# Reciprocal square root in place of Ln and Exp in a clustered-attention block, with a table set of its own

### What does this kernel compute?

```python
h = _layernorm(x) * (1 + ca) + sa
x = x + ga * attn(h)
h = _layernorm(x) * (1 + cb) + sb
x = x + gb * ffn(h)              # routed by argmax, capacity by token order

def attn(h):
    Q = _l2_normalize(layernorm(h) * ln_weight + ln_bias)
    K = _l2_normalize(k_weight)
    s = jnp.clip(jnp.einsum('nh,ih->ni', Q, K), -1.0 + 1e-06, 1.0 - 1e-06)
    B = jnp.power(1.0 - jnp.arccos(s) / jnp.pi, 9)
    X = jnp.einsum('ni,ih->nh', B, q_weight)
    return _l2_normalize(X) + bias
```

### Which lines change?

`r` forms the root with two functions in place of three: Square, then Abs_reciprocal_sqrt with scale -1 and bias 1. That function is in another table set, so each batch loads a third set (`roots`) ahead of its first root and goes back to the others at its arctangents. The two roots of a batch's first half move together behind both powers of the batch before and behind the copy of the second query half.

```diff
+RSQRT = "abs_reciprocal_sqrt_and_small"
...
                 act.activation(t.rearrange("p (a t) -> p a t", a=2), score[:, 2 * p:2 * p + 2, :],
                                ACT.Square).then_inc(sq_done, 1)
                 act.wait_ge(sq_done, n + 1)
-                act.activation(t, t, ACT.Ln, scale=-1.0, bias=1.0).then_inc(ln_done, 1)
-                act.wait_ge(ln_done, n + 1)
-                act.activation(t, t, ACT.Exp, scale=-0.5).then_inc(root_ready, 1)
+                act.activation(t, t, ACT.Abs_reciprocal_sqrt, scale=-1.0, bias=1.0).then_inc(root_ready, 1)
...
                 act.preload_act_table_set(LN_EXP)
+
+            def roots(b):
+
+                if 0 <= b < NB:
+                    act.preload_act_table_set(RSQRT)
...
                 run(e1, b - 1, 0)
                 run(e2, b - 4, 2)
                 run(v, b - 2)
-                run(r, b - 1, 0, 0)
                 run(xs, b - 3, 2)
                 if b == 0:
                     keys_copy()
                 run(ex, b - 4)
                 run(w, b - 2, 0)
                 run(e1, b - 1, 1)
+                run(w, b - 2, 1)
+                roots(b - 1)
+                run(r, b - 1, 0, 0)
                 run(r, b - 1, 0, 1)
-                run(w, b - 2, 1)
                 run(e2, b - 3, 0)
```

More of the change, by code:

```diff
@@ L146, in adaln_block @@
         q_ready, q_turned, q_evac = (sem(n) for n in ("q_ready", "q_turned", "q_evac"))
-        score_ready, sq_done, ln_done, root_ready, tan_ready = (
-            sem(n) for n in ("score_ready", "sq_done", "ln_done", "root_ready", "tan_ready"))
+        score_ready, sq_done, root_ready, tan_ready = (
+            sem(n) for n in ("score_ready", "sq_done", "root_ready", "tan_ready"))
         atan_done, lnp_done, prob_ready = (sem(n) for n in ("atan_done", "lnp_done", "prob_ready"))
```

### What did one profiled run look like?

The page is one execution under the profiler, slowest core; times in us unless marked ns, Lnnn a source line. Parts: engine busy times, 40 slices in busy tenths (PEclk is TensorE's granted clock), DMA queues, the critical chain, the costliest instruction groups (busy, mean ns, idle before and its releaser), DMA issues.

```text
span 187.8 us, 2248 instructions
## 1 busy us (share of the span) xinstructions
PE 108.2 (58%) x554; PEld 74.4 (40%) x554; DVE 157.3 (84%) x558; ACT 127.8 (68%) x176; POOL 116.0 (62%) x149
## 2 busy tenths in 40 slices
PE   0491292827404977720394992289793499776440
PEld 0270140303104927300392770229482249665330
DVE  2699999977899977999999999969698908897764
ACT  3006126699993998999399799979999993531100
POOL 1436676696848299988787934887334608635910
PEclk9997569696975699995589999669999579975555
DMA  5880000000000000000000000000100001100112
GB/s 173 226 314 3 0 0 0 0 0 0 2 2 3 0 0 2 0 0 0 2 0 0 3 0 2 0 0 39 72 3 0 0 0 56 61 2 0 48 63 112
DMA packets 3516, 5.58 MB, mean 30 GB/s; under 512 B 432, under 2 KB 1712, under 8 KB 3504
## 3 DMA queue, kind: packets, MB, share of 16 engines
q1 hardware_dynamic: 2832, 5.11, 7.7%
q10 hardware_dynamic: 672, 0.33, 0.6%
HBM read 3.35 MB, written 2.10 MB: 29 GB/s over the span
## 4 chain that ended last, share of the span: by engine, by line
DVE 48%; POOL 17%; issue 10%; PE 10%; ACT 9%; DMA 3%; SPq 0%; DVEq 0%; POOLq 0%; ACTq 0%
POOL rs L222 8%; DVE bn L471 6%; DVE yc L486 5%; DVE yg L486 5%; DVE x L598 4%; DVE prob L571 4%; PE score L882 3%; PE xps L870 3%; DMA xin<-in_x_dram 3%; DVE st L474 3%; DVE gsq L479 2%; ACT xsq L416 2%; DVE yg L507 2%; DVE ya L486 2%; POOL rs L221 2%
## 5 line engine op out<-in xcount | busy, mean ns | idle before, releaser
L222 POOL TENSOR_TENSOR rs<-rs,minus_half 128x4 f32<-128x4 f32 (+1 forms) x42 | 43.2, 1029 | 3.5
L851 PE MATMUL score<-q_t,k_t 128*128 128x512 f32 x64 | 36.8, 715 | 4.4 <-ACT q_t L373 2.4
L870 PE MATMUL xps<-q_w,prob 128*128 128x128 f32 x240 | 30.4, 288 | 2.6 <-DVE xa L585 2.6
L870 PEld LDWEIGHTS xps<-q_w,prob 128*128 128x128 f32 x240 | 29.8, 205 | 4.6 <-issue 4.6
L836 PE MATMUL turn<-ident,yq 128*128 128x128 f32 x32 | 6.6, 342 | 34.8 <-DVE yq L562 34.8
L851 PEld LDWEIGHTS score<-q_t,k_t 128*128 128x128 f32 x64 | 13.4, 228 | 19.6 <-issue 16.3
L571 DVE SCALAR_TENSOR_TENSOR prob<-root,score 128x1024 f32<-128x1024 f32 x16 | 19.3, 1205 | 2.0 <-ACT root L387 2.0
L382 ACT ACTIVATE root<-score 128x1024 f32<-128x1024 f32 x16 | 16.4, 1024 | 6.7 <-PE score L851 6.6
L836 PEld LDWEIGHTS turn<-ident,yq 128*128 128x128 f32 x32 | 4.2, 170 | 40.3 <-DVE yq L562 40.3
L221 POOL TENSOR_SCALAR rs<-ss 128x4 f32<-128x4 f32 (+1 forms) x17 | 4.0, 237 | 24.9 <-ACT xsq L416 15.4
L486 DVE TENSOR_SCALAR yc<-x,st,rs 128x128 f32<-128x128 f32 x32 | 18.1, 624 | 0.0
(11 more groups left out here) (120 smaller groups left out, 263.8 us busy)
## 6 DMA issues: line engine op xcount, KB each, us to landing
xin<-in_x_dram SPq DMA_DIRECT2D x4, 512.0 KB, 8.9
out_dram<-res SPq DMA_DIRECT2D x8, 256.0 KB, 2.0
k_sb<-in_k_weight_dram ACTq DMA_DIRECT2D x1, 256.0 KB, 3.2
wmod_sb<-in_wmod_dram SPq DMA_DIRECT2D x1, 256.0 KB, 5.9
rows_b<-in_rows_dram SPq DMA_DIRECT2D x1, 256.0 KB, 7.7
q_w<-in_q_weight_dram SPq DMA_DIRECT2D x1, 256.0 KB, 8.7
wmod_sb<-in_wmod_dram SPq DMA_DIRECT2D x1, 128.0 KB, 3.1
wer<-in_weg_dram ACTq DMA_DIRECT2D x1, 68.0 KB, 7.2
```

The lines of the kernel that those rows point to most:

```text
L222: pool.tensor_tensor(dst, dst, minus_half[:, 0:src.shape[1]], ALU.pow).then_inc(signal, 1)
L851: last = pe.matmul(score[:, 2 * p + i, :], k_t[:, k * P:(k + 1) * P], q_t[:, b % 2, h * HT:(h + 1) * HT], start=True, stop=True)
L870: last = pe.matmul(xb[:, j, :], prob[:, b % 2, j0 // HJ, k, t * P:(t + 1) * P], q_w[:, k, :], start=(k == 0), stop=(k == KC - 1))
```

### How fast was the old version?

| | |
|---|---|
| time, median of 3 runs (us) | 188.9 (188.05 to 189.59) |
| span of the profiled execution (us) | 187.8 |
| ScalarE busy in the span | 127.8 us (68%) |
| VectorE busy | 157.3 us (84%) |
| GpSimd busy | 116.0 us (62%) |
| TensorE busy | 108.2 us (58%) |
| VectorE busy in 60 to 90 us, 90 to 120 us | 27.15, 29.37 us |
| ScalarE busy in the same | 28.91, 25.56 us |
| chain that ended last, by engine | DVE 48%, POOL 17%, issue 10%, PE 10%, ACT 9% |
| VectorE's waits for `root` | 2.0 us, 3 times |

### What was predicted before the run?

VectorE was taken to set the pace where the change acts, ScalarE to be on the path in batch 3. Delays 3.5 + 4.7 + 4.7 + 0.3 = 13.2, less about 1.5, gave 11.7 us slower: 200.6 us, range 194.5 to 206.

### Did it help?

Slower: a run takes 10.2% more time than it did.

The changed kernel took 208.19 us (median of 4 runs, 206.71 to 210.24) against 188.48 for the kernel before in the same series: ratio 1.1024, 95% interval 1.0968 to 1.108. It is 19.7 us slower, against 11.7 forecast, and lies outside the range. One of the four executions, that of 210.24 us, is a slow one and is left out of the ratio, but not of the median. The profiled execution took 207.31 us, with a span of 205.6 (before: 187.8), so the trace has 17.8 us of the difference to explain. A span is shorter than the time of its own execution, by 1.7 us here and by about as much in every other execution on record.

What follows compares the result with a forecast made beforehand.

Steps and rivals of the forecast that it cites:

- batch 3 ends near level: Batch 3, ScalarE on the path: root and load add 3.4 us, three exponentials less take 3.2; 0.3 us counted in the sum.
- The waits: VectorE's first product of a batch stands for the late first root: 3.5, 4.7 and 6.7 us in batches 0 to 2.
- the give-back: Some 2 us return in batch 2 as normalizations beside GpSimd get faster; about 1.5 us of VectorE's small waits are swallowed.
- The strongest counter-case, 183 us,: Delayed VectorE work has room later in each batch, so half of ScalarE's 11.8 us come through; faster was given 0.04.

### Why was the prediction right in direction and too small?

The prediction said: the first roots of a batch come behind the copy of the second query half, the ninth powers and a table load; VectorE, which goes in order, stands for them at its first product; some of that comes back; batch 3 ends near level; 200.6 us in all, 11.7 more than before.

**Main cause: the place of the first root in ScalarE's order.** With the new order and the three old functions, without a table load more, the kernel took 208.76 us, as much as with the whole change (208.19; 188.48 before). With the new function, and the first root of each batch put back behind the arctangents, ahead of the powers and the copy, it took 191.14 us, though it loads three more tables than the change. VectorE waited 22.3 us for roots in four waits after the change, 2.0 before.

**The waits, sized rightly.** Forecast for VectorE's first product were 3.5, 4.7 and 6.7 us for batches 0 to 2; VectorE's waits were 3.61, 4.84 and 6.77, and the delay grew by 3.6, 4.6 and 6.7. The times of copy, powers, load, square and root in the kernel before add up to the path, as VectorE's work releases the copy and then waits for what follows it.

**What failed first: the give-back.** The prediction took 2 us back in batch 2, as slow normalizations beside GpSimd would get faster, and 1.5 for small waits of VectorE, 3.5 in all. VectorE's waits at the first products of batches 0 to 2 add up to 15.2 us, and at the last of them the kernel was 14.8 us later: 0.4 us had come back. GpSimd (POOL) before (batch 2), and VectorE's normalization beside it:

```profile
96.56 1.28 POOL L270 TENSOR_TENSOR yg<-yg,rows_b 128x512 f32<-128x512 f32 x1 [0.61 <-DVE yg L486]
97.92 1.28 POOL L271 TENSOR_TENSOR yg<-yg,rows_b 128x512 f32<-128x512 f32 x1
```

```profile
96.34 3.20 DVE L486 TENSOR_SCALAR yc<-x,st,rs 128x128 f32<-128x128 f32 x4
```

and after:

```profile
111.38 1.26 POOL L271 TENSOR_TENSOR yg<-yg,rows_b 128x512 f32<-128x512 f32 x1 [7.50 <-DVE yg L491]
112.72 1.26 POOL L272 TENSOR_TENSOR yg<-yg,rows_b 128x512 f32<-128x512 f32 x1
```

```profile
111.15 3.18 DVE L491 TENSOR_SCALAR yc<-x,st,rs 128x128 f32<-128x128 f32 x4
```

GpSimd's work there is released by VectorE's own `yg`, which stands behind the product that waits. So it stood 7.50 us with VectorE and then ran beside the same four normalizations, 3.18 us for them against 3.20. With one more table load of 1.28 us ahead of the first root of each batch, the distance from first product to first product grew by 1.34, 1.32 and 0.82 us, and the time by 5.4 us: a batch has next to no slack for such a delay.

**What was left out: TensorE's clock.** Between VectorE's first product of batch 2 and the query copy of batch 3 the delay grew by 1.6 us with no wait for a root. TensorE stood 5.65 us after the first score products behind that product, and from 118 to 124 us its granted clock was 0.60, a mix of its levels of 1.2 and 2.4 GHz; in the corresponding stretch before it was 1.00. The score products at its end took 2.88 us, in the kernel before 1.88; after and before:

```profile
117.96 2.15 PE L916 MATMUL zps<-wer_b,y_t 128*128 128x136 f32 x8 [5.65 <-issue]
119.91 1.06 PE L896 MATMUL turn<-ident,yc 128*128 128x128 f32 x4
120.76 2.88 PE L856 MATMUL score<-q_t,k_t 128*128 128x512 f32 x4
```

```profile
103.18 1.17 PE L911 MATMUL zps<-wer_b,y_t 128*128 128x136 f32 x8 [2.40 <-issue]
104.18 0.60 PE L891 MATMUL turn<-ident,yc 128*128 128x128 f32 x4
104.62 1.88 PE L851 MATMUL score<-q_t,k_t 128*128 128x512 f32 x4
```

With eight unread products in the gap the clock there was 1.00 and 1.5 of the 1.6 us were gone. The time did not fall (208.21 against 207.27 us beside it): in batch 3 TensorE now stood 4.27 us ahead of the scores, where it had stood 2.75, its clock fell to 0.76, and the stretch took 14.1 us instead of 11.2. The Trainium skill, "TensorE: Matmul & The Clock Gate", section "HAM oscillation — how this bites in real kernels", describes a kernel in which waits between bursts leave each next burst at the low clock. The trace shows that behind the gap of 5.65 us, but not behind every one: after the 2.73 us that TensorE idled at 149 to 152 us the clock was 1.00, as it had been just before.

**What failed second: batch 3.** The prediction had it end near level (+0.3 us) since ScalarE was on the path with as much work as before. From the query copy to the arctangents' load it took 161.70 - 142.73 = 19.0 us, against 143.04 - 126.36 = 16.7: +2.3 us. The starts, before and after:

```profile
126.36 0.60 ACT L373 ACTIVATE q_t<-turn 128x512 f32<-128x512 f32 x1 [1.20 <-PE turn L836]
143.04 1.28 ACT L391 ACT_TABLE_LOAD   x1
```

```profile
142.73 0.60 ACT L374 ACTIVATE q_t<-turn 128x512 f32<-128x512 f32 x1 [2.70 <-PE turn L841]
161.70 1.28 ACT L390 ACT_TABLE_LOAD   x1
```

The chain of waits after the change goes another way there (start us, us):

```profile
149.44 1.06 ACT root L386
150.52 1.23 DVE prob L576
151.76 0.14 issue
151.89 1.95 PE score L856 x4
153.85 0.93 PE zps L916 x8
154.77 0.44 PE turn L896 x4
155.21 1.72 PE score L856 x4
156.93 3.58 PE xps L875 x32
160.54 1.14 ACT xsq L420 x8
161.70 1.28 ACT L390
```

VectorE's product frees the score bank that TensorE's next scores need, and TensorE goes in order: projections, transposes, more scores and the query-weight products stand behind. The sum of ScalarE's own work was nearly right (its terms, 3.4 more and 3.2 less, leave 0.2, where it took 0.3; ScalarE was busy 16.8 us in the stretch against 16.4), but it was not what bounded the stretch: ScalarE stood idle for 2.1 us of it, 0.2 before.

**The sum.** Forecast 3.5 + 4.7 + 4.7 + 0.3 - 1.5 = 11.7. In the trace 3.6 + 4.6 + 6.7 + 1.6 + 2.3 - 0.9 = 17.9, the span's 17.8 but for rounding. The terms are the delays at the first products of batches 0, 1 and 2, the stretch with the lower clock, batch 3, and the end of the kernel. At the end TensorE's granted clock was 0.80 against 0.69 before; that this is the cause of the 0.9 us is not shown. The medians differ by 1.9 us more than the two profiled spans, as the profiled execution before was slower than its median and that after faster.

**The strongest counter-case, 183 us,** had half of ScalarE's shorter work come through. With the old order and one function of the root left out, ScalarE had 16.9 us less to do and no load more, and the kernel took 186.36 us, 2.3 less than before. A shorter root alone had no more than that to win; no other order was tried with it.

### What carries over to other kernels?

Ask of work that is moved on an in-order engine who waits for it and where it stood ready before: here a root that lay ready ahead of a query copy came behind it, and 11 us less work became 20 us more time. The root belonged in ScalarE's idle time before that copy; three table loads more bought that place and saved 17 us, though the kernel stayed 2.5 us above the one before. A delay between two engines that release each other was paid nearly in full in each batch here: count nothing as given back unless the trace shows work that is not itself released by the delayed engine.

### What was not expected of the hardware?

A switch of tables costs its load alone here. After the change the powers' last function runs from 103.62 for 1.91 us, the load starts at 105.55, and the square starts at 106.85: 1.30 us from load to next function. Four extra loads ahead of the first roots lengthened VectorE's waits there by 1.29 or 1.30 us each, and the kernel by 5.4 us in all. The Trainium skill, "ScalarE: Activation LUTs", section "What ACT_TABLE_LOAD costs", gives 1283 ns for the load and about 1380 ns for a drain on top. The load agrees. The drain shows in no switch of these runs: where work is ready behind a load it starts 1.28 to 1.30 us after the load's start, and where ScalarE comes straight from another function the load starts at most 0.12 us after that function ends. The measurement decides. The Trainium skill, "ScalarE: Activation LUTs", section "Rules for kernel authors", says to group by table set. Here the grouped order took 208.19 us with 13 loads, and the less grouped one 191.14 us with 16.
